# Audio tower, token scan: GpSimd keeps one product per step, VectorE takes its other elementwise work

**Profile.** One profiled execution on the slowest core, in us unless ns is written; L12 is line 12 of the kernel. 1 busy time (PEld: TensorE's weight loads), 2 busy tenths in 40 slices (PEclk: granted clock), 3 DMA queues, 4 the chain that ended last, 5 costly groups with the idle time before them and its releaser, 6 DMA issues. The chain is left out here.

```text
span 10041.0 us, 75753 instructions
## 1 busy us (share of the span) xinstructions
PE 3587.3 (36%) x15350; PEld 2181.8 (22%) x15351; DVE 7545.8 (75%) x15915; ACT 1161.2 (12%) x4517; POOL 4282.8 (43%) x2003
## 2 busy tenths in 40 slices
PE   7612961322222222222222222222222222365382
PEld 4402740111111111111111111111111111244261
DVE  3452543599999999999999999999999999644211
ACT  2201320000000000000000000000000000143020
POOL 0034025255555555555555555555555555300202
PEclk8856985555555555555555555555555555576696
DMA  3012221100000000000000000000000000000141
GB/s 119 21 51 71 77 76 47 37 4 4 4 4 4 4 4 4 4 4 4 4 4 4 4 4 4 4 4 4 4 4 4 4 4 4 16 2 1 52 134 57
DMA packets 352620, 218.39 MB, mean 22 GB/s; under 512 B 104274, under 2 KB 331907, under 8 KB 352579
## 3 DMA queue, kind: packets, MB, share of 16 engines
q1 hardware_dynamic: 336195, 184.38, 6.5%
q0 software_dynamic: 16384, 33.59, 1.1%
HBM read 131.85 MB, written 85.97 MB: 22 GB/s over the span
## 5 line engine op out<-in xcount | busy, mean ns | idle before, releaser
L1304 PE MATMUL banks<-scan_prod_r,ident 128*128 128x512 f32 x1024 | 960.3, 1093 | 0.0
L1259 POOL TENSOR_TENSOR scan_write<-scan_in_part,scan_c 128x2048 f32<-128x2048 f32 x128 | 467.4, 3652 | 813.6 <-DVE scan_keep_last L1415 813.6
L1292 PE MATMUL banks<-scan_same_b,scan_bind_wide 128*128 128x128 f32 x256 | 101.8, 501 | 1889.0 <-DVE scan_bind_wide L1410 1889.0
L1254 POOL TENSOR_TENSOR scan_prod<-scan_slots,scan_w 128x896 f32<-128x896 f32 x128 | 219.3, 1713 | 1171.0 <-DVE scan_w L1400 1171.0
L1262 POOL TENSOR_TENSOR scan_write<-scan_write,scan_write_u 128x2048 f32<-128x2048 f32 x128 | 668.6, 5224 | 10.0
L1405 DVE TENSOR_TENSOR scan_prod<-scan_slots,scan_w 128x1216 f32<-128x1216 f32 x128 | 637.5, 4980 | 4.4
L1285 PE MATMUL banks<-ident,scan_xh 32*64 32x32 f32 x512 | 106.5, 299 | 1461.6 <-DVE scan_xh L1482 1046.4
L1482 DVE SCALAR_TENSOR_TENSOR scan_xh<-scan_xhb,scan_rstd,scan_ln_b 128x64 f32<-128x64 f32 x128 | 580.7, 4537 | 4.5
L1266 POOL TENSOR_TENSOR scan_slots<-scan_slots,scan_write 128x2048 f32<-128x2048 f32 x128 | 575.1, 4493 | 10.0
L1436 DVE CUSTOM_DVE_ANT_0 scan_junk<-scan_qkv 128x16 f32<-128x16 f32 x256 | 563.8, 2202 | 8.8
L1248 POOL TENSOR_TENSOR scan_outer_m<-scan_dv,scan_kn 128x256 f32<-128x256 f32 x256 | 158.2, 618 | 879.7 <-DVE scan_dv L1453 879.7
(11 more groups left out here) (485 smaller groups left out, 11096.0 us busy)
## 6 DMA issues: line engine op xcount, KB each, us to landing
experts_w<-in_L_ffn_w_dram SPq DMA_DIRECT2D x128, 256.0 KB, 2.8
scan_in_rep<-record SPq DMA_DIRECT2D x516, 40.0 KB, 1.7
experts_x<-dispatched SPq DMA_DIRECT2D x288, 64.0 KB, 1.8
results<-experts_y SPq DMA_DIRECT2D x288, 64.0 KB, 1.6
dispatched<-attn_zeros SPq DMA_DIRECT2D x1, 16384.0 KB, 59.9
dispatched<-attn_zeros SPq DMA_DIRECT2D x1, 8192.0 KB, 88.1
experts_xe<-dispatched SPq DMA_DIRECT2D x64, 128.0 KB, 2.6
results<-experts_y SPq DMA_DIRECT2D x64, 128.0 KB, 1.8
```

Of the source, the lines that this page charges most:

```text
L1259: step(pool.tensor_tensor(write[:, :, :], in_wr[n].unsqueeze(1).to_broadcast([P, N, V]), wide(c1), ALU.mult))
L1304: pe.matmul(R_[:, :], core.ident[:, :], prod_r[:, 16 * k:16 * k + 16, :].rearrange("p n d -> p (n d)"), start=k == 0, stop=False)
```

**Timings so far.**

| what | value |
| --- | --- |
| time, median of two runs | 10027.65 us (10024.49 to 10030.81) |
| the profiled execution: its time is its span | 10041.0 us |
| one step of the scan, L1436 of the first layer to the next such one (5004.04 to 5056.80 us, the ends of its stretched part) | 52.76 us |
| DVE busy, 2200 to 8500 us | 5938.57 of 6300.00 us |
| POOL busy, 2200 to 8500 us | 3497.99 of 6300.00 us |
| PE granted clock, 2200 to 8500 us | 0.53 |
| L1399 DVE, 128x64, two SBUF inputs | 219 ns |
| L1403 DVE, 128x64 | 1720 ns |
| L1455 DVE, 128x16, and L1453 of the same shape | 693 and 235 ns |
| L1462 DVE, 128x32 | 711 ns |
| L1363 DVE, 128x832 | 1547 ns |
| L1439 DVE, 128x512 | 684 ns |
| L1257 POOL, 128x2112, the product that stays | 3746 ns |

**Computes.**

```python
a = softmax(einsum('bd,bnd->bn', q, slots) / scale)       # 64 slots of 128 numbers
read = einsum('bn,bnd->bd', a, slots)
g = sigmoid(a)[..., None]
slots = (1 - g) * slots + g * (a[..., None] * wr[:, None, :])
bindings = einsum('bn,bnd->bd', ba, slots)                # ba depends on the token alone
xh = xh + bindings @ bp_w + bp_b
for l in range(2):                                        # delta-rule memories St[l], 16 x 16 per head
    q, k, v, beta = projections of xh;  k = k / (|k| + 1e-6)
    Sl = Sl + (beta * (v - Sl k)) k^T
    xh = layernorm(xh + (Sl q) @ dn_wo[l] + dn_bo[l])
g2 = sigmoid(ba)[..., None]
slots = (1 - g2) * slots + g2 * (ba[..., None] * xh[:, None, :] @ sup_w + sup_b)
```

**Patch.** In the loop GpSimd keeps only the product of the slots with the read weights, now behind nothing but those weights. VectorE does the whole product for the bindings, the two operations of each memory's update, and the slots' update, as a multiplication by `keep` and two additions. The queries of the next step's logits are one product and one sum instead of three each.

```diff
-    PER = 60
+    PER = 66
@@ GpSimd
-                pool.sem_inc(S["mem_ready"], Z.L)
-                pool.sem_inc(S["slots_ready"], 1)
...
-                        def update_memory(l):
-                            pool.wait_ge(S["dv_ready"], t * 2 + l + 1)
-                            step(pool.tensor_tensor(outer_m, dv[l] (wide), kn[l] (wide), ALU.mult))
-                            pool.tensor_tensor(mem[l], mem[l], outer_m, ALU.subtract).then_inc(S["mem_ready"], 1)
...
-                        pool.wait_ge(S["w2_ready"], t + 1)
-                        pool.tensor_tensor(prod[:, 0:RB], slots[:, 0:RB], w2[:, 0:RB] (wide), ALU.mult).then_inc(S["bound"], 1)
-                        pool.wait_ge(S["bound"], t + 1)
-                        pool.wait_ge(S["ax_ready"], t + 1)
+                        pool.wait_ge(S["ax_ready"], i * 2 + n + 1)
                         pool.tensor_tensor(prod_r, slots, a (wide), ALU.mult).then_inc(S["prod_r_ready"], 1)
-                        pool.wait_ge(S["coef_ready"], t + 1)
-                        step(pool.tensor_tensor(write, in_wr[n] (wide), wide(c1), ALU.mult))
-                        pool.tensor_tensor(write_u, slots[:, N + 1:M] (wide), wide(keep_last), ALU.mult).then_inc(S["outer_done"], 1)
-                        pool.wait_ge(S["outer_done"], t + 1)
-                        step(pool.tensor_tensor(write, write, write_u, ALU.add))
-                        update_memory(0)
-                        pool.wait_ge(S["queried"], t + 1)
-                        step(pool.tensor_tensor(slots, slots, wide(keep), ALU.mult))
-                        pool.tensor_tensor(slots, slots, write, ALU.add).then_inc(S["slots_ready"], 1)
-                        pool.wait_ge(S["slots_ready"], t + 2)
-                        update_memory(1)
@@ VectorE
-                        dve.wait_ge(S["slots_ready"], t + 1)
-                        step.tick(dve.tensor_tensor(prod[:, RB:M], slots[:, RB:M], w2[:, RB:M] (wide), ALU.mult))
+                        step.tick(dve.tensor_tensor(prod, slots, spread(w2, M), ALU.mult))
...
-                        step.tick(query(in_q[m], 0, R1))
                         dve.wait_ge(S["xh_in_psum"], t + 1)
...
                             if l == 0:
-                                step.tick(query(in_q[m], R1, R2))
+                                step.tick(query(in_q[m], 0, M))
                             else:
-                                step.tick(summed(R1, R2))
+                                dve.wait_ge(S["prod_r_ready"], t + 1)
+                                step.tick(dve.tensor_tensor(slots, slots, spread(keep), ALU.mult))
...
-                            dve.wait_ge(S["mem_ready"], t * 2 + l + 1)
...
+                            step.tick(dve.tensor_tensor(outer_m, dv[l] (wide), kn[l] (wide), ALU.mult))
                             if l == 0:
-                                query(in_q[m], R2, M).then_inc(S["queried"], 1)
-                                step.tick(summed(0, R1))
+                                step.tick(dve.tensor_tensor(write, in_wr[n] (wide), spread(c1), ALU.mult))
+                                step.tick(dve.tensor_tensor_reduce(junk, in_wr[n], in_q[m], ..., part[:, M:M + 1]))
+                                step.settle()
+                                summed(0, M).then_inc(S["part_ready"], 1)
                             else:
-                                step.tick(dve.tensor_tensor_reduce(junk, in_wr[n], in_q[m], ..., part[:, M:M + 1]))
-                                dve.wait_ge(S["queried"], t + 1)
-                                summed(R2, M).then_inc(S["part_ready"], 1)
+                                step.tick(dve.tensor_tensor(write_u, slots[:, N + 1:M] (wide), spread(keep_last), ALU.mult))
                                 dve.wait_ge(S["read_in_psum"], t + 1)
                                 dve.wait_ge(stored[n], i * 32 + 32)
                                 dve.tensor_reduce(out_r[n], R_, X, ALU.add).then_inc(S["read_ready"], 1)
+                                step.settle()
+                                step(dve.tensor_tensor(slots, slots, write, ALU.add))
+                            step.tick(dve.tensor_tensor(mem[l], mem[l], outer_m, ALU.subtract))
+                            if l == 1:
+                                step.tick(dve.tensor_tensor(slots, slots, write_u, ALU.add))
                             dve.wait_ge(S["o_in_psum"], t * 2 + l + 1)
...
-                        dve.wait_ge(S["outer_done"], t + 1)
```

More of the change, by code:

```diff
@@ L1237, in _ @@
                     pool.memset(mem[l][:, :, :], 0.0).then_inc(S["consts_ready"], 1)
-                pool.sem_inc(S["mem_ready"], Z.L)
-                pool.sem_inc(S["slots_ready"], 1)
                 with pool.Fori(0, STEPS // 2) as i:
-                    step.enter(i, 2 * (Z.L + 3))
                     for n in range(2):
-                        t = i * 2 + n
-                        wide = lambda ap: ap[:, 0:N].unsqueeze(2).to_broadcast([P, N, V])
-                        def update_memory(l):
-                            pool.wait_ge(S["dv_ready"], t * 2 + l + 1)
[L1248 to L1251, removed]
-                        pool.wait_ge(S["w2_ready"], t + 1)
-                        pool.tensor_tensor(prod[:, 0:RB, :], slots[:, 0:RB, :], w2[:, 0:RB].unsqueeze(2).to_broadcast([P, RB, V]), ALU.mult).then_inc(S["bound"], 1)
-                        pool.wait_ge(S["bound"], t + 1)
-                        pool.wait_ge(S["ax_ready"], t + 1)
-                        pool.tensor_tensor(prod_r[:, :, :], slots[:, :, :], a[:, :].unsqueeze(2).to_broadcast([P, M, V]), ALU.mult).then_inc(S["prod_r_ready"], 1)
-                        pool.wait_ge(S["coef_ready"], t + 1)
-                        step(pool.tensor_tensor(write[:, :, :], in_wr[n].unsqueeze(1).to_broadcast([P, N, V]), wide(c1), ALU.mult))
-                        pool.tensor_tensor(write_u[:, :, :], slots[:, N + 1:M, :].to_broadcast([P, N, V]), wide(keep_last), ALU.mult).then_inc(S["outer_done"], 1)
-                        pool.wait_ge(S["outer_done"], t + 1)
-                        step(pool.tensor_tensor(write[:, :, :], write[:, :, :], write_u[:, :, :], ALU.add))
-                        update_memory(0)
-                        pool.wait_ge(S["queried"], t + 1)
-                        step(pool.tensor_tensor(slots[:, 0:N, :], slots[:, 0:N, :], wide(keep), ALU.mult))
-                        pool.tensor_tensor(slots[:, 0:N, :], slots[:, 0:N, :], write[:, :, :], ALU.add).then_inc(S["slots_ready"], 1)
-                        pool.wait_ge(S["slots_ready"], t + 2)
-                        update_memory(1)
-                    step.leave(STEPS // 2)
@@ L1403, in _ @@
                         step(dve.tensor_tensor_reduce(junk2[:, :], w2[:, 0:N], last[:, :], 1.0, 0.0, ALU.mult, ALU.add, w2[:, N + 1:M]))
-                        dve.wait_ge(S["slots_ready"], t + 1)
-                        step.tick(dve.tensor_tensor(prod[:, RB:M, :], slots[:, RB:M, :], w2[:, RB:M].unsqueeze(2).to_broadcast([P, M - RB, V]), ALU.mult))
+                        step.tick(dve.tensor_tensor(prod[:, :, :], slots[:, :, :], spread(w2, M), ALU.mult))
                         step(dve.tensor_tensor_reduce(junk[:, :], gab[:, 0:N], col(n, Z.BA), 1.0, 0.0, ALU.mult, ALU.add, cwr[:, :]))
-                        dve.wait_ge(S["bound"], t + 1)
                         step(dve.tensor_reduce(bind[:, :], prod[:, :, :].rearrange("p n d -> p d n"), X, ALU.add))
@@ L1427, in _ @@
                             if l == 0:
-                                step.tick(query(in_q[m], R1, R2))
+                                step.tick(query(in_q[m], 0, M))
                             else:
-                                step.tick(summed(R1, R2))
+                                dve.wait_ge(S["prod_r_ready"], t + 1)
+                                step.tick(dve.tensor_tensor(slots[:, 0:N, :], slots[:, 0:N, :], spread(keep), ALU.mult))
                             dve.wait_ge(S["qkv_in_psum"], t * 2 + l + 1)
@@ L1457, in _ @@
                                               part_of[:, :].unsqueeze(2).to_broadcast([P, J, DH]), ALU.mult).then_inc(S["no_ready"], 1)
+                            step.tick(dve.tensor_tensor(outer_m[:, :, :], dv[l][:, :].unsqueeze(2).to_broadcast([P, DH, DH]),
+                                                        kn[l][:, :].unsqueeze(1).to_broadcast([P, DH, DH]), ALU.mult))
                             if l == 0:
-                                query(in_q[m], R2, M).then_inc(S["queried"], 1)
-                                step.tick(summed(0, R1))
-                            else:
-                                step.tick(dve.tensor_tensor_reduce(junk[:, 0:V], in_wr[n], in_q[m], 1.0, 0.0, ALU.mult, ALU.add, part[:, M:M + 1]))
-                                dve.wait_ge(S["queried"], t + 1)
-                                summed(R2, M).then_inc(S["part_ready"], 1)
```

(11 more changed lines are left out.)

**After the run.** Change in run time: -8.6%.

| | before | after |
| --- | --- | --- |
| time, median of two runs | 10027.65 us | 9159.83 us (9159.05 to 9160.61) |
| profiled execution: its time, its span | 10041.0 us for both | 9159.05 us, 9157.3 us |
| ratio to before, 95% interval | | 0.9136 (0.911 to 0.9163) |
| one step of the scan | 52.91 us | 46.11 us |

The account below looks back on a forecast made before the run. Each scan step was taken as one VectorE chain, with GpSimd's work in series: 52.8 - 23.9 + 13.1 + 3.0 + 1.2 = 46.2 us; 845 us less over 128 steps, 9180 us, 8 times in 10 between 9050 and 9350.

Parts of the forecast that it names:

- stretched operations back to their own length, the bindings' product whole, queries and sums merged: Scan step: two-SBUF-input VectorE operations lose their waiting on GpSimd, bindings' product 2.6 us less, merging saves 0.6; together 23.9 us.
- five slot operations and four memory operations added to VectorE: Scan step, VectorE: five 128x2048 operations at 2.29 us and four 128x256 at 0.41 us add 13.1 us, all on the path.
- GpSimd's remaining product holds up one operation: Scan step: the 3.75 us product starts when the read weights are ready and holds up L1398 for about 3.0 us.
- idle time that lost its filling: Scan step: bindings' round trip through TensorE and ScalarE and first layer's wait for rstd lose their filling, 0.9 us idle.
- new waits on VectorE's own chain: Scan step: new waits on VectorE's own chain add 0.3 us.
- The feared case: VectorE's full-width two-whole-input operations run at GpSimd's about 2 ns per element: some 7 us more per step, about 10070 us.

**Why the prediction was right.**

The prediction was 9180 us in 9050 to 9350, faster, and 9159.83 us was measured. Its reading held: the kernel became faster because GpSimd's elementwise work had been in series with VectorE's. A VectorE operation with two SBUF inputs did not run while a GpSimd operation with SBUF inputs ran, and ten of GpSimd's eleven operations per step are gone from the loop. The number that shows it: with GpSimd's five operations of the slots' update left out of the kernel before, and VectorE's program and all semaphores kept, the time fell from 10029.99 us (the median of seven executions of the kernel before) to 7930.47 us (one execution), 16.4 us per step. The change gives the same five operations to VectorE, where they take 2.28 us each, 11.4 us. So, as an estimate from these two numbers, moving the slots' update brought some 5 us of the 6.8; no run moves it alone.

The Trainium skill's page "SBUF — State Buffer", section "Who interferes with whom", states such a rule: a VectorE instruction with two SBUF inputs contends with a GpSimd instruction that reads SBUF, one with a single SBUF input outside the two-port modes does not, the contention is an exclusive lock, and the order of issue decides which of the two blocks. The traces here agree on who contends: beside a GpSimd operation of 3.75 us, a 64-element multiplication with two SBUF inputs took 3.18 us instead of 0.22, a reciprocal its usual 0.55 us, and a long sum with one SBUF input 3.75 us instead of 3.67. On the order they are less plain: a VectorE record that began 0.04 us before GpSimd's (5007.78 and 5007.82 us) was the one that ended late, and a record's start may not be the moment of issue.

Point by point, per step, as predicted and as the trace of after shows it:

| term of the sum | predicted | measured |
| --- | --- | --- |
| stretched operations back to their own length, the bindings' product whole, queries and sums merged | -23.9 us | -23.8 us |
| five slot operations and four memory operations added to VectorE | +13.1 us | +13.1 us by their records |
| GpSimd's remaining product holds up one operation | +3.0 us | +2.95 us (3.177 less 0.225) |
| idle time that lost its filling | +0.9 us | +1.2 us |
| new waits on VectorE's own chain | +0.3 us | the rest: -0.3 us |
| sum | -6.6 us | -6.80 us |

- The first term was the claim that decided the sign. It was read from operations whose recorded length had nothing to do with their size, and whose ends fell on GpSimd's ends. Each returned to the length that the same shape had elsewhere in the trace before: 4537 to 286 ns, 3538 to 224, and so on.
- The added work ran as the rate of a smaller operation of the same kind foretold (1.05 ns per element plus 0.14 us, from 678 ns for 512 elements and 946 ns for 768): 2.28 us for 2048 elements, with two whole inputs as with a broadcast one. For the bindings' product the prediction names only the 1.05 ns per element; without the 0.14 us its 2112 elements would come to 2.22 us, and its 2.35 contains both (2.36 measured). The feared case, VectorE at GpSimd's pace with two whole inputs, did not occur: 2282 ns for the slots' addition, where GpSimd had taken 4.49 us for the same one. The prediction also priced that case too high, at 7 us per step and 10070 us: only two of the five slot operations have two whole inputs, and 2.2 us more for each would have given 4.4 us per step and some 9740 us, still faster than before.
- The idle time was undersized, 0.9 us against 1.2. VectorE now waits 0.97 us for the bindings' way through TensorE and ScalarE (109.1 us in 112 steps) and 0.25 us for the first layer's `rstd` (28.5 us in 113).
- The last term is what the other rows leave over, not a measured wait. The prediction added 0.3 us for new waits; in the sum by records 0.3 us are missing instead. Part of that, by argument, is how records add up: of an operation with no wait behind it, the last 0.08 us overlap with the next (an addition of 2.28 us is followed 2.20 us after its start). How long the new waits were stays open. That this error and that of the idle time partly cancel is luck.
- The gain was not all there was to have. The product that the change leaves to GpSimd does not stand at its best place: with it on VectorE as well the kernel took 9064.82 us, and with it held back on GpSimd until VectorE's long one-input sum runs, 8800.42 us.
- Putting only the two memory updates back on GpSimd cost 88 us (9247.65 us), so even small operations there cost VectorE more than doing them itself.

What stays unsplit: how much of the gain the merged queries bring after the idle time that they no longer fill. By the rows they save 1.1 us of records and expose most of the 0.97 us; no run isolates it. Nor was the bindings' product moved by itself.

**What to carry to other kernels.**

Before counting a second engine's work as overlapped, look at the first engine's small operations beside it. If a 64-element operation takes as long as what is left of GpSimd's operation, the two are in series, and busy time is waiting. In this kernel work could then be either moved to the engine that does it in less time (2.28 against 3.6 to 4.5 us for 2048 float32 here) or placed beside operations with one SBUF input or a PSUM input. For the product left on GpSimd the second choice gave the larger gain, 2.83 us per step against 0.71.

**What the runs showed of the hardware.**

- The record of a VectorE operation that starts first is no sign that it goes first: with the memory updates on GpSimd, a 16-element operation's record began at 5007.78 us, GpSimd's at 5007.82, and it was VectorE that ended late, 0.69 us for 0.235 us of work.
- The exclusion seems to work both ways, though no run isolates it. In the kernel before, GpSimd's addition of `write` and `write_u` took 5.22 us while its addition to the slots, the same shape and also with two whole inputs, took 4.49. The first began while a VectorE query was running, with some 0.9 us of it to go. GpSimd's L1260 began with 0.6 us of another query to go (5047.44 us, the query from 5047.37 for 0.68 us) and took 4.10 us, where L1265, like it with a broadcast input, took 3.64. GpSimd's groups of before, 2200 to 8500 us, and the timeline:

```profile
L1262 POOL TENSOR_TENSOR scan_write<-scan_write,scan_write_u 128x2048 f32<-128x2048 f32 x119 | 621.6, 5224 | 9.3
L1266 POOL TENSOR_TENSOR scan_slots<-scan_slots,scan_write 128x2048 f32<-128x2048 f32 x119 | 534.6, 4493 | 9.3
L1260 POOL TENSOR_TENSOR scan_write_u<-scan_slots,scan_keep_last 128x2048 f32<-128x2048 f32 x119 | 487.4, 4095 | 9.3
...
L1265 POOL TENSOR_TENSOR scan_slots<-scan_slots,scan_keep 128x2048 f32<-128x2048 f32 x119 | 432.7, 3637 | 121.9 <-DVE scan_prod_q L1363 121.9
```

```profile
5051.54 0.95 DVE L1363 TENSOR_TENSOR scan_prod_q<-scan_slots,scan_in_part 128x768 f32<-128x768 f32 x1
5051.61 5.22 POOL L1262 TENSOR_TENSOR scan_write<-scan_write,scan_write_u 128x2048 f32<-128x2048 f32 x1
```

- An operation with one PSUM and one SBUF input is not held up. In the kernel before, inside GpSimd's L1265, the addition of L1469, with one input from PSUM, took its 0.21 us, and L1474, with two SBUF inputs, took 2.62 us and ended 0.08 us after GpSimd:

```profile
5009.19 3.64 POOL L1265 TENSOR_TENSOR scan_slots<-scan_slots,scan_keep 128x2048 f32<-128x2048 f32 x1 [1.02 <-DVE scan_prod_q L1363]
...
5009.57 0.21 DVE L1469 TENSOR_TENSOR scan_xhb<-banks,scan_xhb 128x64 f32<-128x64 f32 x1
...
5010.29 2.62 DVE L1474 SCALAR_TENSOR_TENSOR scan_xhb<-scan_xhb,scan_mv,scan_ln_g 128x64 f32<-128x64 f32 x1
```

- GpSimd's pace depends on its inputs: apart from the two operations just named that began beside a query, 2048 elements with a broadcast input took 3.64 to 3.65 us, with two whole inputs 4.49. VectorE took 2.28 us for either.
